# Probabilities scaled on GpSimd, and attention outputs written already transposed

## The chip, the cores and the metric

One core of a Trainium2 chip runs the whole program. TensorE (PE in the profile), VectorE (DVE), ScalarE (ACT), GpSimd (POOL) and SyncE (SP, which only issues transfers here) each run their own instruction stream strictly in the order in which the program wrote it and meet at semaphores. The metric is the device time of the program in microseconds, the median of several runs.

## The reference, cut to what matters

The input is 8 sequences of 256 tokens with 128 features. A small dilated attention with a layer norm makes the stream `x`; then come two layers, each a windowed attention and a gated feed-forward; then a last layer norm of the sum. The part that the change touches is the attention of a layer: 8 heads of 64 features, queries and keys normalised and rotated, windows of 64 tokens that look at themselves and at the window before.

```python
q = l2norm(q) * qs
k = l2norm(k) * ksc
q, k = rotary_xpos(q, k)
sim = einsum('bhwid,bhwjd->bhwij', bq * 8.0, look_around(bk))
attn = softmax(where(mask, -big, sim), axis=-1)
out = einsum('bhwij,bhwjd->bhwid', attn, look_around(bv))
x = x + out @ wo
h = layernorm(shift_token(x)) * lg + lb
a, g = split(h @ w1 + b1)
x = x + (a * gelu(g)) @ w2 + b2
```

The softmax division may be done on the probabilities or, since it is one number for each query and head, on the output of the product with V.

## The kernel before, in words

There are 16 steps: 2 layers times 8 sequences. A step handles the 256 tokens of one sequence as two tiles `t` of 128 tokens. The steps are software-pipelined: each engine runs a function `body(u, norm)` once for each `u`, and in one pass works at the same time on step `u` (projections, rotation, norms of queries and keys), step `p = u-1` (scores, softmax, tile 0's attention), step `o = u-2` (tile 1's attention, the output projection, the layer norm) and step `f = u-3` (the feed-forward). The last passes, with `norm` set, also do the final layer norm of the sequence `b`. Nothing is planned by a scheduler: the order of the calls inside `body`, engine by engine, is the order of the work.

One step's attention goes like this. PE writes the scores of a tile to PSUM (`scores`, L671 to L689). DVE takes the row maximum of all 8 heads (`row_max`, L1210) and forms the bias (`nbias`, L1214). ACT takes the exponentials head by head with their row sums, in two halves of four heads (`exps`, L912), into `probs` and `psums`. PE transposes the probabilities (`transpose_p`, L706), ACT or DVE copies them to `probsT` (L953, L1231), and PE multiplies them with V (`attend`, L723 to L731): the probabilities are the stationary operand, V the moving one, and the result lies in the bank `bank_o` with the queries on the partitions. DVE inverts the sums (`invert_sums`, L1237) and multiplies the output by them while it copies it to `o_sb` (`normalize_o`, L1247). PE transposes `o_sb` (`transpose_o`, L743), ACT copies that to `oT` (`copy_oT`, L928), and PE multiplies it with `wo` (`project_o`, L752). DVE adds the residual (`add_attention`, L1259, into `x_parts`); SP then moves half of the features one token on (L409 to L412), and DVE reads the result for the layer norm (`statistics`, L1274, then `ve`; `normalize_h2`, L1289).

Three orders matter below.

- PE, second half of a pass: `transpose_q(p,1)`, `transpose_k(p,1)`, `ffn_down(f)` (L793), `transpose_o(o,1)`, `project(u,1,0)`, `project(u,1,1)` (L625), `project_o(o,1)`, `project(u,1,2)`, `transpose_p(p,0,*)`, `scores(p,1)`, `transpose_h(u+1)`, `attend(p,0)`; the next pass begins with `transpose_q(u,0)`, `transpose_k(u,0)`, `transpose_o(p,0)`, `transpose_h2`, `transpose_p(p,1,0)`, `project_o(p,0)`, two thirds of `ffn_up` (L780), `transpose_p(p,1,1)`, the rest of `ffn_up`, and the next `scores(.,0)`. `ffn_down` writes to `bank_o`, the bank in which `attend` leaves its result, so it has to wait until that result has been taken out.
- ACT, from the first exponentials: `exps(p,0,0)`, `squares_of(u,0,0)` (L904), `copy_v(u,0)` (L935), `copy_qT(p)` (L919), `squares_of(u,0,1)`, `copy_oT(o,1)`, `exps(p,0,1)`, and so on.
- POOL: `add_rotated(u,0,*)` (L476, into `qrot` and `krot`), `normalize_k(u,0)` (a power, L484, then a product, L489), `add_rotated(u,1,0)`, with `norm` a power for the final norm (L509), `reciprocal_deviation(o)` (L495, from `ve` to `rstd`), `add_rotated(u,1,1)`, the sum `x1b` (L522), `normalize_k(u,1)`.

The DVE order can be read from its rows: row maximum of tile 0, rotations, `kT`, `add_ffn` (L1322), sums of squares (L1191), rotation, `add_attention(o,1)`, rotation, statistics, row maximum of tile 1, `normalize_o(p,0)`, `normalize_h2(o)`, `copy_qT(u)` (L1219), `copy_h2T` (L1298), `copy_kT(u,0)` (L1225), `round_h2T` (L1303), `scale_of_q`, `rest_of_h2T` (L1307), `copy_paT` (L1231), and so on to `gate` (L1315) of the next pass.

Of the kernel before, what the change touches and what calls it, by code (L numbers as in the profile page):

```python
# [12 lines left out]
P = 128  # L13
# [49 lines left out]
def build(nc, x, wqkv, q_scale, k_scale, wo, ln_g, ln_b, w1, b1, w2, b2,  # L63
          c_rotary, c_mask, c_ident, c_group, out):
    with ExitStack() as ctx:  # L65
# [96 lines left out]
        o_sb = sb("o_sb", [P, INNER])  # L162
# [101 lines left out]
        s_pa, s_pb = sem2("s_pa"), sem2("s_pb")  # L264
        s_paT_ps, s_pbT_ps, s_paT, s_pbT = sem2("s_paT_ps"), sem2("s_pbT_ps"), sem2("s_paT"), sem2("s_pbT")
        s_o_ps, s_rsum, s_o = sem2("s_o_ps"), sem2("s_rsum"), sem2("s_o")
        s_oT_ps, s_oT, s_wo_ps, s_x1 = sem2("s_oT_ps"), sem2("s_oT"), sem2("s_wo_ps"), sem2("s_x1")
# [178 lines left out]
        def _(pool):  # L446
# [45 lines left out]

            def reciprocal_deviation(n):
                pool.wait_ge(s_ve, n + 1)
                nc.gpsimd.tensor_tensor(rstd[:, :], ve[:, :], minus_half[:, 0:TILES], ALU.pow).then_inc(s_rstd, 1)  # L495

            def body(u, norm):
                o, b = u - 2, u - LAST_NORM
                if exists(u):
                    add_rotated(u, 0, 0)  # L500
                    add_rotated(u, 0, 1)
                    normalize_k(u, 0)
# [10 lines left out]
                if exists(u):  # L513
                    add_rotated(u, 1, 1)
                if exists(o):
# [3 lines left out]
                    if exists(o - 1):  # L519
# [4 lines left out]
                                                [P, TILES, 2, DIM // 2]), ALU.add).then_inc(s_x1b, 1)  # L524
                if exists(u):
# [13 lines left out]
        def _(pe):  # L539
# [151 lines left out]
            def transpose_p(n, t, half):  # L691
                bank = (bank_t0, bank_t1)[half if t else 1 - half]
                pe.wait_ge((s_pa, s_pb)[half][t], n + 1)
# [7 lines left out]
                elif exists(n - 1):  # L701
                    pe.wait_ge(s_oT[1], n)
# [6 lines left out]
            def attend(n, t):  # L709
# [18 lines left out]
                if t == 0:  # L728
                    for h in range(HEADS):
                        cols = slice(DH * h, DH * h + DH)  # L730
                        last = nc.tensor.matmul(bank_o[0:64, cols], probsT[0:64, SLOT[h], 0:64], V0[0:64, cols],  # L731
# [728 lines left out]
```

## Time and profile before

| what | value |
|---|---|
| time, median of 3 runs | 475.76 us (475.63 to 477.57) |
| the profiled execution's own time | 478.31 us |
| its span, first to last instruction | 476.5 us |
| mean granted TensorE clock | 0.93 of full speed |
| busy: PE, DVE, ACT, POOL | 400.5, 400.1, 312.7, 252.4 us |

Busy time is that of an engine's own instructions; matmuls are pipelined and overlap, so a PE that is called busy isn't a PE at its peak. The profiled execution took 1.8 us more than its span and 2.55 us more than the median of the plain runs.

### The profile page before, as it was taken

The numbers are of one execution on the slowest core, as the hardware profiler recorded it, in microseconds if no ns is written. First come the engines' busy times: TensorE is split into PE (matmuls) and PEld (weight loads), VectorE is DVE, ScalarE is ACT, GpSimd is POOL, SyncE is SP. The second block draws the span as 40 slices with busy tenths as digits, with TensorE's granted clock in tenths as the row PEclk, the third lists the DMA queues.
The fourth block names the chain that finished last, engine by engine and source line by source line (L and its number), as shares of the span: only waits on it lengthen the run. The fifth ranks groups of instructions, "written<-read, shape, count | busy, mean of one in ns | idle before, by whom it ended". The sixth has DMA issues, their size and how long they took to land. (4 is left out here: it accounts for less than half of the span.)

```text
span 476.5 us, 12971 instructions
## 1 busy us (share of the span) xinstructions
PE 400.5 (84%) x4296; PEld 331.1 (69%) x4296; DVE 400.1 (84%) x959; ACT 312.7 (66%) x871; POOL 252.4 (53%) x194
## 2 busy tenths in 40 slices
PE   1556866697989999999999999998989898998854
PEld 0445653476777878787878878786878787877744
DVE  1899937889898988989898989897999999996654
ACT  1443233466768878787787978796777777877521
POOL 0350107858464748474748475657484848573110
PEclk9966557799999999999999999999999999999887
DMA  8720022001041101011120111310202020101000
GB/s 184 243 70 1 16 52 77 1 35 48 27 103 40 49 34 50 33 50 47 36 71 29 60 38 44 103 45 30 66 27 66 27 66 27 57 29 57 7 17 23
DMA packets 28088, 24.82 MB, mean 52 GB/s; under 512 B 9589, under 2 KB 21023, under 8 KB 28063
## 3 DMA queue, kind: packets, MB, share of 16 engines
q1 hardware_dynamic: 28063, 24.50, 17.7%
q8 instruction: 14, 0.23, 0.2%
q14 instruction: 11, 0.09, 0.1%
HBM read 5.97 MB, written 1.05 MB: 15 GB/s over the span
## 5 line engine op out<-in xcount | busy, mean ns | idle before, releaser
L912 ACT ACTIVATE probs<-banks,nbias,sc 128x128 f32<-128x128 f32 x256 | 113.9, 463 | 72.3 <-DVE nbias L1214 72.3
L484 POOL TENSOR_TENSOR rnorm<-ssf,minus_half 128x16 f32<-128x16 f32 x32 | 93.4, 2920 | 108.3 <-DVE ssf L1198 108.3
L476 POOL TENSOR_TENSOR qrot<-rot_c,rot_s 128x512 f32<-128x512 f32 x32 | 40.7, 1272 | 36.0 <-DVE rot_s L1182 36.0
L912 ACT ACTIVATION_READ_ACCUMULATOR probs<-banks,nbias,sc 128x1 f32 x256 | 53.7, 210 | 0.0
L625 PE MATMUL banks<-wqkv_hi,hT_hi 128*128 128x512 f32 (+1 forms) x96 | 44.0, 458 | 6.5 <-ACT squares L904 4.1
L1179 DVE TENSOR_TENSOR rot_c<-banks,rot_tab 128x512 f32<-128x512 f32 x64 | 43.8, 684 | 1.8 <-PE banks L625 1.7
L1182 DVE TENSOR_TENSOR rot_s<-banks,rot_tab 128x512 f32<-128x512 f32 x64 | 43.5, 680 | 0.0
L706 PE MATMUL banks<-ident,probs 128*128 128x128 f32 x256 | 37.8, 281 | 5.2 <-ACT probs L912 4.2
L1191 DVE TENSOR_REDUCE ss<-squares 128x16 f32<-128x1024 f32 x32 | 38.8, 1212 | 2.7 <-ACT squares L904 2.3
L476 POOL TENSOR_TENSOR krot<-rot_c,rot_s 128x512 f32<-128x512 f32 x32 | 40.7, 1273 | 0.0
L904 ACT ACTIVATE squares<-banks 128x512 f32<-128x512 f32 x64 | 38.0, 602 | 3.5 <-DVE rot_s L1182 3.5
L1210 DVE TENSOR_REDUCE smax<-banks 128x8 f32<-128x1024 f32 x32 | 38.8, 1213 | 1.4 <-PE banks L685 1.4
L625 PE MATMUL banks<-wqkv_lo,hT_hi 128*128 128x512 f32 (+1 forms) x96 | 39.4, 411 | 0.0
L625 PE MATMUL banks<-wqkv_hi,hT_lo 128*128 128x512 f32 (+1 forms) x96 | 39.0, 407 | 0.0
L706 PEld LDWEIGHTS banks<-ident,probs 128*128 128x128 f32 x256 | 29.9, 144 | 11.4 <-ACT probs L912 7.2
L960 ACT ACT_TABLE_LOAD x29 | 37.2, 1283 | 0.5
L752 PE MATMUL banks<-wo_sb,oT 128*128 128x128 f32 (+1 forms) x256 | 36.4, 287 | 0.7 <-ACT oT L928 0.7
L723 PE MATMUL banks<-V,probsT 128*64 128x64 f32 x512 | 36.7, 225 | 0.0
L752 PEld LDWEIGHTS banks<-wo_sb,oT 128*128 128x128 f32 x256 | 33.6, 199 | 4.4 <-issue 1.6
L723 PEld LDWEIGHTS banks<-V,probsT 128*64 128x64 f32 x512 | 32.2, 138 | 5.4 <-issue 5.4
L685 PE MATMUL banks<-kT,qT 64*64 64x128 f32 x512 | 36.0, 280 | 0.0
L489 POOL TENSOR_TENSOR knorm<-krot,rnorm 128x512 f32<-128x512 f32 x32 | 33.8, 1057 | 2.5
(118 smaller groups left out, 1075.1 us busy)
## 6 DMA issues: line engine op xcount, KB each, us to landing
V<-V_next SPq DMA_DIRECT2D x32, 256.0 KB, 2.3
xs<-X SPq DMA_DIRECT2D x16, 128.0 KB, 2.1
Vmix<-V_next SPq DMA_DIRECT2D x16, 128.0 KB, 2.4
Vmix<-V SPq DMA_DIRECT2D x16, 128.0 KB, 2.4
wqkv_sb<-in_L_ffn_wqkv_dram SPq DMA_DIRECT2D x2, 768.0 KB, 8.2
a_xv<-in_L_attn_x_dram SPq DMA_DIRECT2D x4, 256.0 KB, 7.2
X<-a_xn SPq DMA_DIRECT2D x8, 128.0 KB, 2.6
out_dram<-wqkv_sb SPq DMA_DIRECT2D x8, 128.0 KB, 1.8
```

The source lines that it names most:

```text
L476: nc.gpsimd.tensor_tensor((qrot, krot)[which][t][:, :], rot_c[t][:, which, :], rot_s[t][:, which, :], ALU.add).then_inc((s_qrot, s_krot)[w ...
L484: nc.gpsimd.tensor_tensor(rnorm[t][:, :], ssf[:, :], minus_half[:, :], ALU.pow).then_inc(s_rnorm[t], 1)
L625: last = nc.tensor.matmul(bank[:, :], h[:, P * t:P * t + P], w[:, bass.ds(layer(n), 1), which, :].rearrange("p o n -> p (o n)"), start=(i ...
L706: last = nc.tensor.transpose(bank[:, P * j:P * j + P], probs[t][:, 4 * half + j, :], ident[:, :])
L723: last = nc.tensor.matmul(bank_o[64:P, cols], probsT[:, SLOT[h], 64:P], (V1 if t else V0)[:, cols], start=True, stop=True)
L752: last = nc.tensor.matmul(bank_o[:, 0:DIM], oT[:, j, :], wo_sb[:, bass.ds(layer(n), 1), j, :].rearrange("p o n -> p (o n)"), start=(j == 0 ...
L904: nc.scalar.activation(squares[:, which, :], (bank_q, bank_k)[which][:, :], ACT.Square).then_inc(done[t], 1)
L912: last = nc.scalar.activation(probs[t][:, h, :], bank_s[:, half, P * (h % 4):P * (h % 4) + P], ACT.Exp, bias=nbias[t][:, h:h + 1], scale=s ...
L1179: nc.vector.tensor_tensor(heads(rot_c[t][:, which, :]), heads(bank[:, :]), table[:, :, 2 * which, :].broadcast_to([P, HEADS, DH]), ALU.mult)
L1182: nc.vector.tensor_tensor(heads(rot_s[t][:, which, :]).rearrange(half, s=2), heads(bank[:, :]).rearrange(half, s=2)[:, :, ::-1, :], table[ ...
L1191: nc.vector.tensor_reduce(ss[:, :], squares[:, :, :].rearrange("p w (h d) -> p (w h) d", d=DH), AX.X, ALU.add).then_inc(s_ss[t], 1)
L1210: nc.vector.tensor_reduce(smax[t][:, :], bank_s[:, :, :].rearrange("p a (h j) -> p (a h) j", j=P), AX.X, ALU.max).then_inc(s_smax[t], 1)
```

## The change: what it does

The probabilities are multiplied by their inverse sums before they are transposed. DVE inverts the sums of each half of a tile by itself (four small reciprocals in a step in place of two), and GpSimd multiplies each half, 128 partitions by 4 heads by 128 keys, in place (`normalize_p`, four in a step). `transpose_p` now waits for GpSimd and not for ACT. In `attend` the operands change places: V is stationary, the transposed probabilities are moving, and the result comes out with the features on the partitions, which is what `project_o` needs. So `normalize_o`, `transpose_o` and the tile `o_sb` are gone, `copy_oT` copies `bank_o` at once, and `ffn_down` waits for that copy in place of `normalize_o`. Tile 0's queries of both windows are now multiplied in one matmul of 128 columns for each head.

```diff
+            def normalize_p(n, t, half):
+                pool.wait_ge((s_ra, s_rb)[half][t], n + 1)
+                slots = slice(4 * half, 4 * half + 4)
+                nc.gpsimd.tensor_tensor(probs[t][:, slots, :], probs[t][:, slots, :],
+                                        rsums[t][:, slots].unsqueeze(2).broadcast_to([P, 4, P]), ALU.mult
+                                        ).then_inc((s_pna, s_pnb)[half][t], 1)
...
             def body(u, norm):
-                o, b = u - 2, u - LAST_NORM
+                p, o, b = u - 1, u - 2, u - LAST_NORM
                 if exists(u):
                     add_rotated(u, 0, 0)
                     add_rotated(u, 0, 1)
+                if exists(p):
+                    normalize_p(p, 0, 0)
+                    normalize_p(p, 0, 1)
+                if exists(u):
                     normalize_k(u, 0)
...
                 if exists(u):
                     add_rotated(u, 1, 1)
+                if exists(p):
+                    normalize_p(p, 1, 0)
                 if exists(o):
                     pool.wait_ge(s_x1[0], o + 1)
...
+                if exists(p):
+                    normalize_p(p, 1, 1)
                 if exists(u):
                     normalize_k(u, 1)
...
             def transpose_p(n, t, half):
-                pe.wait_ge((s_pa, s_pb)[half][t], n + 1)
+                pe.wait_ge((s_pna, s_pnb)[half][t], n + 1)
...
-                    for h in range(half, HEADS, 2):
-                        cols = slice(DH * h, DH * h + DH)
-                        last = nc.tensor.matmul(bank_o[64:P, cols], probsT[:, SLOT[h], 64:P],
-                                                (V1 if t else V0)[:, cols], start=True, stop=True)
-                        if t == 1:
-                            last = nc.tensor.matmul(bank_o[0:64, cols], probsT[:, SLOT[h], 0:64], Vmix[:, cols],
+                for j in range(BLOCKS):
+                    for queries, values in (((slice(0, P), V0),) if t == 0 else
+                                            ((slice(0, 64), Vmix), (slice(64, P), V1))):
+                        for odd in range(2):
+                            h = 2 * j + odd
+                            last = nc.tensor.matmul(bank_o[64 * odd:64 * odd + 64, P * j + queries.start:P * j + queries.stop],
+                                                    values[:, DH * h:DH * h + DH], probsT[:, SLOT[h], queries],
                                                     start=True, stop=True)
...
-            def transpose_o(n, t):
...
             def ffn_down(n):
                 if exists(n + 2):
-                    pe.wait_ge(s_o[1], n + 2)
+                    pe.wait_ge(s_oT[1], n + 2)
...
             def copy_oT(n, t):
-                act.wait_ge(s_oT_ps[t], n + 1)
+                act.wait_ge(s_o_ps[t], n + 1)
...
-                nc.scalar.activation(oT[:, :, :].rearrange("p a b -> p (a b)"), bank_t0 if t else bank_o, ACT.Copy
+                nc.scalar.activation(oT[:, :, :].rearrange("p a b -> p (a b)"), bank_o, ACT.Copy
...
+            def invert_sums(n, t, half):
+                dve.wait_ge((s_pa, s_pb)[half][t], n + 1)
                 if exists(n - 1):
-                    dve.wait_ge(s_o[t], n)
-                nc.vector.reciprocal(rsums[t][:, :], psums[t][:, :]).then_inc(s_rsum[t], 1)
+                    dve.wait_ge((s_pna, s_pnb)[half][t], n)
+                slots = slice(4 * half, 4 * half + 4)
+                nc.vector.reciprocal(rsums[t][:, slots], psums[t][:, slots]).then_inc((s_ra, s_rb)[half][t], 1)
-
-            def normalize_o(n, t):
...
                     add_ffn(f)
+                if exists(p):
+                    invert_sums(p, 0, 0)
                 if exists(u):
                     sum_squares(u, 0)
                     rotate(u, 1, 0)
+                if exists(p):
+                    invert_sums(p, 0, 1)
                 if exists(o) and not ending(u):
                     add_attention(o, 1)
...
                     copy_kT(u, 0)
+                if exists(p):
+                    invert_sums(p, 1, 0)
                 if exists(o):
                     round_h2T(o)
...
                 if exists(p):
+                    invert_sums(p, 1, 1)
                     copy_paT(p)
```

## Rows read from the trace of the kernel before

**Rows 1.** Window of one period: us; busy us of PE, PEld, DVE, ACT, POOL; clock

```profile
245.66:268.37 22.71, 21.75 (x254) 18.41 (x248) 20.31 (x46) 18.30 (x54) 14.27 (x11) 1.00 0.14 43
```

**Rows 2.** Timeline of DVE: row maxima of tile 0 (start, duration in us, instruction)

```profile
133.33 1.22 DVE L1210 TENSOR_REDUCE smax<-banks 128x8 f32<-128x1024 f32 x1
...
314.91 1.22 DVE L1210 TENSOR_REDUCE smax<-banks 128x8 f32<-128x1024 f32 x1
...
433.52 1.23 DVE L1210 TENSOR_REDUCE smax<-banks 128x8 f32<-128x1024 f32 x1 [0.23 <-PE banks L685]
```

**Rows 3.** Timeline of DVE, one steady period (in brackets the idle time before)

```profile
246.84 1.21 DVE L1210 TENSOR_REDUCE smax<-banks 128x8 f32<-128x1024 f32 x1
...
252.13 0.43 DVE L1322 TENSOR_TENSOR X<-banks,mask 128x256 f32 x1 [0.25 <-PE banks L793]
...
255.11 0.29 DVE L1259 TENSOR_TENSOR x_parts<-banks,X 128x128 f32<-128x128 f32 x1
...
256.52 0.19 DVE L1237 RECIPROCAL rsums<-psums 128x8 f32<-128x8 f32 x1
...
258.21 0.49 DVE L1274 BATCH_NORM_STATS2 st<-x_parts 128x6 f32<-128x128 f32 x2 [1.46 <-DMA x_parts<-x_parts]
...
260.41 0.88 DVE L1214 SCALAR_TENSOR_TENSOR nbias<-smax,sc 128x8 f32<-128x8 f32 x1
261.21 0.68 DVE L1247 TENSOR_TENSOR o_sb<-banks,rsums 128x512 f32<-128x512 f32 x1
261.81 0.59 DVE L1289 TENSOR_SCALAR h2n<-x_parts,mv,rstd 128x128 f32<-128x128 f32 x2
262.32 0.68 DVE L1219 COPY qT<-banks 128x512 f32<-128x512 f32 x1
...
264.05 0.28 DVE L1303 CAST h2T_hi<-h2T 128x256 fp32r<-128x256 f32 x1
```

**Rows 4.** Timeline of ACT, same period: the copy of the output

```profile
252.50 0.60 ACT L928 ACTIVATE oT<-banks 128x512 f32<-128x512 f32 x1 [0.32 <-PE banks L743]
```

**Rows 5.** Timeline of PE, the same and the preceding period

```profile
240.54 0.66 PE L706 MATMUL banks<-ident,probs 128*128 128x128 f32 x4 [0.35 <-ACT probs L912]
...
245.89 0.49 PE L685 MATMUL banks<-kT,qT 64*64 64x128 f32 x5
...
250.46 1.50 PE L793 MATMUL banks<-w_sb,wqkv_sb 114*128 114x128 f32 x12
251.84 0.63 PE L743 MATMUL banks<-ident,o_sb 128*128 128x128 f32 x4
...
258.09 1.15 PE L723 MATMUL banks<-V,probsT 128*64 128x64 f32 x16
...
260.24 0.66 PE L645 MATMUL banks<-ident,qrot 128*128 128x128 f32 x4
```

**Rows 6.** Timeline of POOL, the same period

```profile
253.97 2.91 POOL L484 TENSOR_TENSOR rnorm<-ssf,minus_half 128x16 f32<-128x16 f32 x1 [1.29 <-DVE ssf L1198]
...
260.00 1.27 POOL L476 TENSOR_TENSOR krot<-rot_c,rot_s 128x512 f32<-128x512 f32 x1
```

**Rows 7.** Groups by line and shape (busy us, mean ns, idle before)

```profile
L489 POOL TENSOR_TENSOR knorm<-krot,rnorm 128x512 f32<-128x512 f32 x32 | 33.8, 1057 | 2.5
L509 POOL TENSOR_TENSOR f_rstd<-f_ve,minus_half 128x2 f32<-128x2 f32 x8 | 5.7, 711 | 17.3 <-DVE f_ve L1344 17.3
```

**Rows 8.** Timelines of POOL and DVE in a period with the final norm

```profile
378.37 1.27 POOL L476 TENSOR_TENSOR krot<-rot_c,rot_s 128x512 f32<-128x512 f32 x1
...
378.97 1.44 DVE L1289 TENSOR_SCALAR h2n<-x_parts,mv,rstd 128x128 f32<-128x128 f32 x2
```

**Rows 9.** Timeline of PE around its longest idle time of the stage

```profile
331.61 1.11 PE L743 MATMUL banks<-ident,o_sb 128*128 128x128 f32 x4 [2.21 <-DVE o_sb L1247]
```

**Rows 10.** Windows of PE there (us, busy, granted clock, DMA share, GB/s)

```profile
332.00:332.50 0.50, 0.50 (x4) 0.50 0.00 0
...
334.50:335.00 0.50, 0.50 (x4) 0.54 0.00 0
```

More of the change, by code:

```diff
@@ L161, in build @@
         Vmix = sb("Vmix", [P, INNER])
-        o_sb = sb("o_sb", [P, INNER])
         oT = sb("oT", [P, BLOCKS, P])
@@ L264, in build @@
         s_pa, s_pb = sem2("s_pa"), sem2("s_pb")
+        s_ra, s_rb, s_pna, s_pnb = sem2("s_ra"), sem2("s_rb"), sem2("s_pna"), sem2("s_pnb")
         s_paT_ps, s_pbT_ps, s_paT, s_pbT = sem2("s_paT_ps"), sem2("s_pbT_ps"), sem2("s_paT"), sem2("s_pbT")
-        s_o_ps, s_rsum, s_o = sem2("s_o_ps"), sem2("s_rsum"), sem2("s_o")
-        s_oT_ps, s_oT, s_wo_ps, s_x1 = sem2("s_oT_ps"), sem2("s_oT"), sem2("s_wo_ps"), sem2("s_x1")
+        s_o_ps, s_oT, s_wo_ps, s_x1 = sem2("s_o_ps"), sem2("s_oT"), sem2("s_wo_ps"), sem2("s_x1")
         s_h2 = sem("s_h2")
@@ L700, in transpose_p @@
                     pe.wait_ge(s_kT[1], n + 1)
-                elif exists(n - 1):
-                    pe.wait_ge(s_oT[1], n)
                 else:
@@ L720, in attend @@
                     pe.wait_ge((s_paT, s_pbT)[half][t], n + 1)
-                    for h in range(half, HEADS, 2):
-                        cols = slice(DH * h, DH * h + DH)
-                        last = nc.tensor.matmul(bank_o[64:P, cols], probsT[:, SLOT[h], 64:P],
-                                                (V1 if t else V0)[:, cols], start=True, stop=True)
-                        if t == 1:
-                            last = nc.tensor.matmul(bank_o[0:64, cols], probsT[:, SLOT[h], 0:64], Vmix[:, cols],
-                                                    start=True, stop=True)
[L728 to L731, printed above, removed]
-                                                start=True, stop=True)
-                last.then_inc(s_o_ps[t], 1)
-            def transpose_o(n, t):
-                bank = bank_t0 if t else bank_o
-                pe.wait_ge(s_o[t], n + 1)
-                if t == 1 and exists(n + 1):
-                    pe.wait_ge(s_qT[1], n + 2)
-                elif t == 1:
-                    pe.wait_ge(s_paT[1], n + 1)
-                for j in range(BLOCKS):
-                    last = nc.tensor.transpose(bank[:, P * j:P * j + P], o_sb[:, P * j:P * j + P], ident[:, :])
-                last.then_inc(s_oT_ps[t], 1)
+                for j in range(BLOCKS):
[5 more added lines that the diff above has]
+                                                    values[:, DH * h:DH * h + DH], probsT[:, SLOT[h], queries],
+                                                    start=True, stop=True)
+                last.then_inc(s_o_ps[t], 1)
             def project_o(n, t):
                 pe.wait_ge(s_oT[t], n + 1)
-                pe.wait_ge(s_o[t], n + 1)
                 if t == 1 and exists(n - 1) and exists(n + 1):
@@ L803, in body @@
                     transpose_k(p, 0)
-                if exists(o):
-                    transpose_o(o, 0)
                 if exists(f):
@@ L815, in body @@
                     ffn_up(f, 1)
-                    transpose_o(o, 1)
                     ffn_up(f, 2)
@@ L840, in body @@
                     ffn_down(f)
-                if exists(o):
-                    transpose_o(o, 1)
                 if exists(u):
@@ L1356, in body @@
                 p, o, f, b = u - 1, u - 2, u - 3, u - LAST_NORM
-                if exists(o):
-                    invert_sums(o, 1)
                 if ending(u):
-                    normalize_o(o, 1)
                     gate(f, (0, 1))
@@ L1367, in body @@
                     row_max(p, 0)
-                if exists(o) and not ending(u):
-                    normalize_o(o, 1)
                 if exists(u):
@@ L1384, in body @@
                 if exists(p):
-                    invert_sums(p, 0)
                     scale_of_q(p, 1)
@@ L1395, in body @@
                     row_max(p, 1)
-                    normalize_o(p, 0)
                 if exists(o) and not ending(u):
```

14 lines of the change are left out of this document (removed).

## The prediction

> **What bounds the kernel now.** I read the busy times of one steady period first. Of 22.71 us PE is busy 21.75 and DVE 20.31, ACT 18.30, GpSimd only 14.27 [rows 1]; the reader should see two engines near their limit and one with room, which is what makes the change look good. Then the row maxima of tile 0, as the mark M of a period: eight periods of 22.70 between 133.33 and 314.91, and five with the final norm in the 118.61 up to 433.52 [rows 2]. Then the timelines of one period, engine by engine, with M = 246.84 [rows 3 to 6]: each engine works its list in order, so what counts is not how busy an engine is but when each result is asked for. Two idle times of DVE are the ones to see: 0.25 before `add_ffn`, for `ffn_down`, and 1.46 before the statistics, for the shifted rows [rows 3].
>
> **What the change removes.** On DVE two `normalize_o`, 0.60 each from start to next start (261.21 to 261.81) [rows 3]; two more reciprocals come, 0.19 each, so DVE saves 0.8 to 0.9 a period. On PE two `transpose_o`, 0.63 each [rows 5]; and `attend(p,0)`, which took 2.15 (258.09 to 260.24) [rows 5]. Its new form streams 8 heads of 128 columns with two heads side by side; no row shows it. It lies between half of that, 1.07, since two halves of the array then work at once, and 2.15; I take 1.1. PE saves some 2.3 a period. All of it is worth something only if PE and DVE don't wait longer elsewhere, and there I find two new waits.
>
> **First wait: `ffn_down` behind the copy of the output.** `ffn_down(f)` needs `bank_o` free. Before, DVE took the result out early and `ffn_down` ran at 250.46, M + 3.62 [rows 5]. Now it waits for `copy_oT(o,1)`, and that is far back in ACT's list: behind four exponentials of tile 0, two squares and two copies. In the trace this copy started at 252.50 after 0.32 of idle time, so ACT could reach it at 252.18 and finish it, 0.60 later, at 252.78: M + 5.94 [rows 4]. Removing the transposes before it gains just that 0.32. So `ffn_down` starts 2.3 later. Queued behind it on PE are the projections of tile 1, `project_o`, and the transposes of the probabilities; behind its result on DVE `add_ffn`, which followed `ffn_down`'s start by 1.67 (252.13): M + 7.61 in place of M + 5.29. The first `normalize_o` lies ahead of that wait, so its 0.60 only lengthens it.
>
> **Second wait: the layer norm behind GpSimd's list.** From `add_ffn` DVE took 2.98 to `add_attention` (255.11) [rows 3]; two reciprocals of 0.19 [rows 3] come into this stretch, and the second, for `normalize_p(p,0,1)`, ends at 7.61 + 2.98 + 0.38 = M + 10.97. GpSimd then multiplies. No row shows this operation; `knorm` has the same number of elements and the same kind of broadcast, 1.06, and the sums with two full inputs take 1.27 [rows 6, 7]; I take 1.06, the form it is nearest to, with 1.27 as the upper bound and, since the operand is in place, 1.0 as the lower one. Behind it in the list are `normalize_k(u,0)`, which before could start at 253.97 (M + 7.13), `add_rotated(u,1,0)` and the power that makes `rstd`. From the start of the first to the start of what follows `rstd` took 6.03 (253.97 to 260.00) [rows 6]. So `rstd` comes at 10.97 + 1.06 + 6.03 = M + 18.06, where it came at M + 13.2. DVE asks for it earlier: the statistics follow `add_attention` by 3.10 (the shifts), M + 14.07, and the rest up to `normalize_h2` took 3.00 (258.21 to 261.21) [rows 3]: M + 17.1 at the latest. DVE waits 1 to 2 us; the second `normalize_o`, which stood just there, saves nothing.
>
> **A third cost, which depends on a lock.** When `rstd` ends, GpSimd goes straight on to `krot` (1.27) [rows 6], and DVE, woken by the same event, issues `h2n` behind it. In the period shown `h2n` took 0.59 for both tiles; in one with the final norm it started 0.60 into a `krot` and took 1.44 [rows 3, 8]. In the same way `nbias`, eight elements wide, took 0.88 and ended at 261.29, where `krot` ended at 261.27 [rows 3, 6]. So I let `h2n` wait out `krot`: 18.06 + 1.27 and some 0.35 for the last tile, M + 19.68; by the undisturbed row it would be M + 18.6.
> The Trainium skill (SBUF — State Buffer, Who interferes with whom) says that VectorE's second port pair is also GpSimd's only one, an exclusive lock that an operation in a two-port mode, or one with two SBUF inputs against a reading GpSimd, holds or awaits for a whole instruction. By that rule the period has the extra 1.0 every time, by the undisturbed row never; the 0.88 and the 1.44 side with the rule.
>
> **Up to the next M.** From `copy_qT` to `round_h2T` took 1.73 (262.32 to 264.05) [rows 3]; with the reciprocal of the first half of tile 1, 0.19, M + 21.60. GpSimd multiplies: 22.66. PE needed 5.84 from these transposes to the end of the next scores (240.54 to 246.38) [rows 5]: M + 28.50. Hand-overs between engines, some hundredths each at six places, I estimate at 0.2: 28.7. DVE's own work up to there fits beside PE's.
> PE now idles about 3 us before `h2n` and 2.5 more before the transposes. In the trace, after 2.21 of idle time, the granted clock was 0.50 from 332.0 and 0.54 in the last half microsecond before 335, the lower level (1.2 GHz), and four transposes took 1.11 in place of 0.63 [rows 5, 9, 10]. Low for 3 us or a little more costs 0 (all of it in idle time) to 1.7; I take 0.8. A steady period is then 29.5, against 22.70.
>
> **The sum.** Eight periods at +6.8: 54.4. In the five with the final norm its power, 0.71 [rows 7], also stands ahead of `rstd`: 5 x 30.2 = 151 against 118.6: 32.4. The two periods ahead of 133.33 lack `ffn_down`, and the first of them the layer norm: half the price, 6.8. Start, end and the last two passes, in which GpSimd has little to do: 0. Sum 93.6, on the profiled execution's own 478.31 (its span 476.5 and 1.8 around it): 572. The median of the plain runs lies 2.55 below that execution: 569.
>
> **The rivals.**
> - *Faster: the new waits are covered.* If `copy_oT` and `rstd` came when asked, DVE would stay the bound with 0.85 less a period; 16 times that is 14, so 462. For it speak GpSimd's 8 us of idle time in a period [rows 1]; against it both in-order lists. It decides at `ffn_down`: the copy would have to be done by about M + 3.6, and ACT isn't through its exponentials and squares before M + 5.3 [rows 4]. 3 in 100, and 2 more for a time within 0.5%, which is about what a measurement of this kernel can tell from no change.
> - *Only ACT's order costs; GpSimd is in time.* Then `h2n` starts at about M + 16.7 and ends 0.59 later; with 1.92, 1.06, 5.84 and 0.2 the period is 26.3, +3.6: 13 x 3.6 + 3.6 on 475.8 is 526. It needs GpSimd 1.4 us sooner than its rows allow. 8 in 100.
> - *Both waits, but neither the lock nor the lower clock.* 29.5 less 1.0 and 0.8: 27.7, 13 x 1.8 less: 545. The one disturbed `h2n` and the one idle time shown speak against it, but both may not recur in each period. 18 in 100.
> - *The clock stays low for most of each period.* PE's last stretch of 5.84 and its 1.5 of `ffn_down` then take up to twice as long; at half of that loss, 3.7 in place of 0.8, the period is 32.4: 607. The clock in the trace came back while PE worked on [rows 10]. 9 in 100.
> The Trainium skill (TensorE: Matmul & The Clock Gate, Part 1) has the slow clock as the default that activity lifts; the 0.50 after 2.21 of idle time agrees.
>
> **Numbers.** 6 in 10 for my forecast, 552 to 596, with 569 the likeliest: its lower end is without most of the clock's price and part of the lock's, its upper one with 1.7 for the clock and 1.27 for each of the two products in the chain, 1.3 a period and 17 in all, and a little lost at the lower clock elsewhere. The range from 530 to 596 leaves out the two small cases below it and the low clock above it, some 2 in 10. Faster by over 0.5% 0.03, within it 0.02, slower 0.95.
>
> **What the profile would show.** Right: `ffn_down` waits for `oT` about 2 us in each period; `h2n` waits for `rstd`, and takes over 1 us; `transpose_p(p,1,0)` waits for GpSimd; `attend(p,0)` takes about 1.1; periods near 29.5 with a granted clock well under 1.00 in some windows; GpSimd busy up by 64 x 1.06 = 68 us. Wrong: if the power of `normalize_k(u,0)` starts before M + 10, or `ffn_down` before M + 5, the sum falls with it. What would most likely mislead me is a term counted in the chain that in truth lies beside another one, since the whole forecast is one chain of eight links.

## The result, and the profile after

| | before | after |
|---|---|---|
| time, median | 475.76 us | 586.81 us (586.41 to 587.25) |
| ratio to before, 95% interval | | 1.232 [1.229, 1.236] |
| span of the profiled execution | 476.5 us | 584.7 us |
| mean granted clock | 0.93 | 0.83 |
| busy: PE, DVE, ACT, POOL | 400.5, 400.1, 312.7, 252.4 us | 413.9, 409.7, 316.7, 319.6 us |

The change costs 23%. The time lies inside the forecast range of 530 to 596, 17.8 us above the likeliest value of 569. PE is busier than before with less to do, because it runs at the lower clock more often; DVE too, because it is held up inside its instructions: `h2n` and `h2T_lo` together are busy for 41.9 us, where they were for 20.1. Of the runs further down, those of a4 and h1 lay more than 1.5% apart, so their times are given as a span and without a ratio, and the trace of h1 is one of its longer runs.

The marks M again, the row maxima of tile 0 on DVE [rows 2]; the line is L1201 now:

```profile
139.82 1.23 DVE L1201 TENSOR_REDUCE smax<-banks 128x8 f32<-128x1024 f32 x1 [0.51 <-PE banks L699]
...
386.11 1.22 DVE L1201 TENSOR_REDUCE smax<-banks 128x8 f32<-128x1024 f32 x1 [0.51 <-PE banks L699]
...
539.76 1.23 DVE L1201 TENSOR_REDUCE smax<-banks 128x8 f32<-128x1024 f32 x1 [0.51 <-PE banks L699]
```

Eight steady periods take 386.11 - 139.82 = 246.3 us, 30.79 each (forecast 29.5), and the five with the final norm 153.65, 30.73 each (forecast 30.2). One steady period, with the columns of [rows 1], has an average granted clock of 0.83, where before it was 1.00:

```profile
262.94:293.72 30.78, 23.60 (x220) 19.96 (x222) 21.18 (x45) 18.63 (x54) 18.47 (x15) 0.83 0.10 32
```

Now its links, with M = 262.94. First the copy of the output on ACT, which answers to [rows 4], and PE around it [rows 5]:

```profile
268.32 0.63 ACT L919 ACTIVATE oT<-banks 128x512 f32<-128x512 f32 x1
```

```profile
269.00 1.77 PE L789 MATMUL banks<-w_sb,wqkv_sb 114*128 114x128 f32 x12 [1.87 <-ACT oT L919]
...
271.00 0.63 PE L639 MATMUL banks<-wqkv_lo,hT_hi 128*128 x1
```

The copy ends at 268.95 = M + 6.01 (forecast M + 5.94), and `ffn_down` waits for it 1.87. The projection's matmul of 0.63 behind it is one of 0.39 at the full clock, a detail that matters below. The next view is DVE, which answers to [rows 3]:

```profile
270.94 0.42 DVE L1300 TENSOR_TENSOR X<-banks,mask 128x256 f32 x1 [2.78 <-PE banks L789]
...
273.98 0.17 DVE L1229 RECIPROCAL rsums<-psums 128x4 f32<-128x4 f32 x1
```

```profile
281.18 1.54 DVE L1267 TENSOR_SCALAR h2n<-x_parts,mv,rstd 128x128 f32<-128x128 f32 x2 [0.53 <-POOL rstd L501]
...
284.37 0.17 DVE L1229 RECIPROCAL rsums<-psums 128x4 f32<-128x4 f32 x1
...
284.75 1.22 DVE L1285 TENSOR_TENSOR h2T_lo<-h2T,h2T_hi 128x256 fp32r<-128x256 f32 x1
...
293.72 1.23 DVE L1201 TENSOR_REDUCE smax<-banks 128x8 f32<-128x1024 f32 x1 [0.51 <-PE banks L699]
```

`add_ffn` waits 2.78 and starts at M + 8.00 (forecast 7.61). `h2n` waits 0.53 for `rstd` and then takes 1.54 where it took 0.59 [rows 3]. `h2T_lo`, a subtraction between buffers, takes 1.22, where its mean in the kernel before was 0.45. GpSimd's list shows why, and answers to [rows 6]:

```profile
274.23 1.04 POOL L495 TENSOR_TENSOR probs<-probs,rsums 128x512 f32<-128x512 f32 x1 [1.66 <-DVE rsums L1229]
...
280.43 0.71 POOL L501 TENSOR_TENSOR rstd<-ve,minus_half 128x2 f32<-128x2 f32 x1
281.11 1.26 POOL L475 TENSOR_TENSOR krot<-rot_c,rot_s 128x512 f32<-128x512 f32 x1
284.61 1.08 POOL L495 TENSOR_TENSOR probs<-probs,rsums 128x512 f32<-128x512 f32 x1 [2.23 <-DVE rsums L1229]
```

The second product starts at M + 11.29 and takes 1.04 (forecast 10.97 and 1.06), `rstd` ends at M + 18.20 (18.06), `krot` runs from 281.11 to 282.37 over the first half of `h2n`, and the first product of tile 1 ends at 285.69 = M + 22.75 (22.66). PE's `attend(p,0)` and its last stretch:

```profile
278.08 1.09 PE L738 MATMUL banks<-probsT,V 128*64 128x128 f32 x16 [0.21 <-ACT probsT L944]
...
282.77 0.44 PE L757 MATMUL banks<-ident,h2n 128*128 128x128 f32 x2 [2.57 <-DVE h2n L1267]
285.74 1.12 PE L718 MATMUL banks<-ident,probs 128*128 128x128 f32 x4 [2.54 <-POOL probs L495]
286.65 1.92 PE L748 MATMUL banks<-wo_sb,oT 128*128 x8
...
290.87 0.60 PE L718 MATMUL banks<-ident,probs 128*128 128x128 f32 x4
```

```profile
283.00:284.00 1.00, 0.21 (x2) 0.00 (x0) 1.00 (x3) 1.00 (x6) 0.00 (x0) 0.98 0.00 0
284.00:285.00 1.00, 0.00 (x0) 0.00 (x0) 1.00 (x5) 0.98 (x5) 0.39 (x1) 0.50 0.00 0
...
288.00:289.00 1.00, 1.00 (x6) 1.00 (x6) 0.64 (x3) 0.00 (x0) 0.00 (x0) 0.50 0.00 0
290.00:291.00 1.00, 1.00 (x8) 1.00 (x7) 0.53 (x3) 0.44 (x1) 0.58 (x1) 0.60 0.00 0
291.00:292.00 1.00, 1.00 (x11) 0.96 (x9) 0.68 (x2) 0.93 (x2) 1.00 (x1) 1.00 0.00 0
```

PE waits 2.57 for `h2n` and 2.54 for the product. The granted clock is at the lower level (0.50, 1.2 GHz) from 284 on, still while PE works from 285.74, and back at 1.00 only from 291. So the four transposes take 1.12 (0.66 in [rows 5]), and from the product's end to the next row maximum there are 8.03 us, where the forecast had 5.84 + 0.2 + 0.8 = 6.84.

The page's groups (busy us, mean ns of one, idle time before and its main releaser) confirm GpSimd's added load, forecast as 68:

```profile
L495 POOL TENSOR_TENSOR probs<-probs,rsums 128x512 f32<-128x512 f32 x64 | 67.0, 1047 | 98.2 <-DVE rsums L1229 98.2
```

### The profile page after: what moved, and what is told of

Read it like the earlier page. It is cut to its first block, busy times and chain, and to the rows that moved or that the text cites. A ratio compares the mean times of both kernels' runs of the same rounds, so it can differ in the third digit from the quotient of the medians.

```text
span 584.7 us, 12251 instructions
## 1 busy us (share of the span) xinstructions
PE 413.9 (71%) x3912; PEld 340.3 (58%) x3912; DVE 409.7 (70%) x959; ACT 316.7 (54%) x871; POOL 319.6 (55%) x258
## 4 chain that ended last, share of the span: by engine, by line
PE 32%; POOL 28%; issue 22%; DVE 8%; ACT 6%; DMA 2%; SPq 1%; DVEq 0%; POOLq 0%; ACTq 0%
POOL rnorm L483 9%; PE banks L776 8%; POOL probs L495 6%; PE banks L748 5%; PE banks L718 4%; PE banks L789 4%; POOL qrot L475 4%; POOL krot L475 4%; PE banks L639 2%; POOL rstd L501 2%; PE banks L699 2%; PE banks L593 2%; PE banks L738 2%; ACT probs L903 2%; PE banks L582 2%
## 5 line engine op out<-in xcount | busy, mean ns | idle before, releaser
L495 POOL TENSOR_TENSOR probs<-probs,rsums 128x512 f32<-128x512 f32 x64 | 67.0, 1047 | 98.2 <-DVE rsums L1229 98.2
L718 PE MATMUL banks<-ident,probs 128*128 128x128 f32 x256 | 47.0, 320 | 47.6 <-POOL probs L495 47.6
L718 PEld LDWEIGHTS banks<-ident,probs 128*128 128x128 f32 x256 | 34.8, 164 | 56.2 <-POOL probs L495 54.1
L934 ACT ACTIVATE wqkv_sb<-banks,b_sb 114x256 f32<-114x256 f32 (+1 forms) x48 | 22.7, 473 | 74.2 <-PE banks L776 72.6
L639 PE MATMUL banks<-wqkv_hi,hT_hi 128*128 128x512 f32 (+1 forms) x96 | 48.0, 500 | 7.5 <-ACT squares L895 5.5
L748 PEld LDWEIGHTS banks<-wo_sb,oT 128*128 128x128 f32 x256 | 48.7, 275 | 2.8 <-issue 0.8
L748 PE MATMUL banks<-wo_sb,oT 128*128 128x128 f32 (+1 forms) x256 | 49.3, 357 | 0.6 <-DVE X L1300 0.6
L926 ACT ACTIVATE V_next<-banks 128x512 f32<-128x512 f32 x32 | 19.1, 595 | 55.5 <-PE banks L639 55.5
L789 PE MATMUL banks<-w_sb,wqkv_sb 114*128 114x128 f32 (+1 forms) x192 | 27.5, 294 | 26.4 <-ACT oT L919 25.8
L1201 DVE TENSOR_REDUCE smax<-banks 128x8 f32<-128x1024 f32 x32 | 39.0, 1219 | 9.2 <-PE banks L699 9.2
L789 PEld LDWEIGHTS banks<-w_sb,wqkv_sb 114*128 114x128 f32 (+1 forms) x192 | 23.8, 197 | 30.2 <-ACT oT L919 29.1
```

Of the source, the lines that this page charges most:

```text
L495: nc.gpsimd.tensor_tensor(probs[t][:, slots, :], probs[t][:, slots, :], rsums[t][:, slots].unsqueeze(2).broadcast_to([P, 4, P]), ALU.mult) ...
L639: last = nc.tensor.matmul(bank[:, :], h[:, P * t:P * t + P], w[:, bass.ds(layer(n), 1), which, :].rearrange("p o n -> p (o n)"), start=(i ...
L718: last = nc.tensor.transpose(bank[:, P * j:P * j + P], probs[t][:, 4 * half + j, :], ident[:, :])
L748: last = nc.tensor.matmul(bank_o[:, 0:DIM], oT[:, j, :], wo_sb[:, bass.ds(layer(n), 1), j, :].rearrange("p o n -> p (o n)"), start=(j == 0 ...
L789: last = nc.tensor.matmul(bank_o[:, DIM * t:DIM * t + DIM], gated[0:size, c, P * t:P * t + P], w2_sb[0:size, bass.ds(layer(n), 1), c, :].r ...
L1201: nc.vector.tensor_reduce(smax[t][:, :], bank_s[:, :, :].rearrange("p a (h j) -> p (a h) j", j=P), AX.X, ALU.max).then_inc(s_smax[t], 1)
```

## The experiments

Each kernel is the changed one with the edit shown, unless it says otherwise. T is the mean of the eight steady periods, from the row maxima as above.

| run | edit in words | median us | ratio to before [95%] | T |
|---|---|---|---|---|
| before | | 475.8 | | 22.70 |
| the change | | 586.8 | 1.232 [1.229, 1.236] | 30.79 |
| a1 | no division | 532.1 | 1.114 [1.106, 1.121] | 27.29 |
| a2 | copy ahead on ACT | 557.9 | 1.167 [1.159, 1.174] | 28.40 |
| a3 | `krot` behind the products | 579.0 | 1.211 [1.203, 1.219] | 29.99 |
| a4 | PE kept busy, one stretch | 572.5 to 581.9 | | 29.77 |
| a5 | no division, copy ahead | 489.9 | 1.028 [1.024, 1.032] | 23.99 |
| a6 | PE kept busy, both stretches | 570.6 | 1.199 [1.194, 1.205] | 29.07 |
| a7 | a5, and PE kept busy | 476.0 | 0.999 [0.996, 1.002] | 22.93 |
| b1 | four steps moved | 520.7 | 1.092 [1.085, 1.098] | 26.19 |
| b2 | b1, and PE kept busy | 495.8 | 1.037 [1.032, 1.042] | 24.53 |
| h1 | new form for tile 0 alone | 504.4 to 513.5 | | 25.32 |
| h2 | h1, sums held until `h2n` | 489.3 | 1.026 [1.021, 1.030] | 23.32 |
| h3 | h1, sums held until `h2T_lo` | 500.3 | 1.047 [1.043, 1.051] | 24.02 |

**a2: the first wait.**

```diff
+                if exists(o):
+                    copy_oT(o, 1)
                 if exists(p):
                     exps(p, 0, 0)
...
-                if exists(o):
-                    copy_oT(o, 1)
```

> The changed kernel with one step of ACT moved: the copy of tile 1's output is issued ahead of the exponentials of tile 0 in place of behind them. All of the computation stays. Theory (a chain in which the copy is the first link and GpSimd the second): ffn_down starts about 3.7 to 4.2 us after the row maximum of tile 0 in place of 6.1, everything behind it moves up by as much, the period is some 28.5 in place of 30.8, total near 555 (550 to 562). Rival (the chain hangs on GpSimd alone, the copy is hidden beside it): 583 to 590, with ffn_down early and rstd as late as before.

Measured 557.9 and T = 28.40. PE and DVE in one period, M = 253.51:

```profile
257.54 1.50 PE L789 MATMUL banks<-w_sb,wqkv_sb 114*128 114x128 f32 x12
```

```profile
259.20 0.42 DVE L1300 TENSOR_TENSOR X<-banks,mask 128x256 f32 x1 [0.48 <-PE banks L789]
```

`ffn_down` starts at M + 4.03 at the full clock (1.50, after 1.77 in the change), `add_ffn` at M + 5.69, 2.31 earlier, and the period is 2.39 shorter: the delay of the copy goes through the whole chain nearly one to one. The rival, a copy hidden beside GpSimd's work, falls.

**a1: no division at all.** All calls of `invert_sums` and `normalize_p` go, and the transposes wait for ACT.

```diff
-                pe.wait_ge((s_pna, s_pnb)[half][t], n + 1)
+                pe.wait_ge((s_pa, s_pb)[half][t], n + 1)
```

> The changed kernel without the softmax's division: the four small reciprocals on DVE and the four multiplications on GpSimd are left out (so the output is not divided by the sums), and the transposes of the probabilities wait for the exponentials directly. ACT's order is kept, so the copy of tile 1's output still stands behind four exponentials. Theory (two waits, the copy on ACT and the products on GpSimd, with the lower clock behind them): the second wait and the lock on h2n lose their cause, the first stays, some 24.4 us a period in place of 30.8, total near 500 (495 to 510). Rival 1 (GpSimd's products are the only loss): 470 or less. Rival 2 (ACT's order makes all of the loss, GpSimd is in time anyway): 575 or more.

Measured 532.1, between the cases, and T = 27.29 in place of 24.4: without the division, half of the loss is gone (54.7 us of 111); ACT's order costs more by itself than I had it. One period, M = 243.09, on PE and DVE:

```profile
249.15 2.42 PE L781 MATMUL banks<-w_sb,wqkv_sb 114*128 114x128 f32 x12 [1.87 <-ACT oT L911]
```

```profile
251.74 0.42 DVE L1292 TENSOR_TENSOR X<-banks,mask 128x256 f32 x1 [3.43 <-PE banks L781]
...
260.24 0.88 DVE L1197 SCALAR_TENSOR_TENSOR nbias<-smax,sc 128x8 f32<-128x8 f32 x1
261.04 1.07 DVE L1259 TENSOR_SCALAR h2n<-x_parts,mv,rstd 128x128 f32<-128x128 f32 x2
```

`ffn_down` waits 1.87 for the copy, falls into the lower clock and takes 2.42 in place of 1.50, so `add_ffn` starts at M + 8.65 and not at M + 7.6. `nbias` (0.88) and `h2n` (1.07) are still held up by GpSimd's sums, and from the end of `h2n` to the next row maximum there are 8.30 us. My figure had counted none of that. The forecast's own rival for this case, ACT's order alone, came to 526.

**a3: the lock.** `krot` moves behind the products of tile 1.

```diff
-                if exists(u):
-                    add_rotated(u, 1, 1)
                 if exists(p):
                     normalize_p(p, 1, 0)
...
                 if exists(u):
+                    add_rotated(u, 1, 1)
                     normalize_k(u, 1)
```

> The changed kernel with one step of GpSimd moved: the last sum of the rotation (krot, which follows rstd at once and runs beside DVE's h2n) is issued behind the products of tile 1 in place of ahead of them. All of the computation stays. Theory (h2n is held up by krot): h2n takes about 0.6 us in place of 1.54, the first product of tile 1 is not reached later, and the period loses about 1.0, total near 573 (568 to 578). Rival (h2n is long for another reason, such as its own wait or the clock): h2n stays near 1.5 and the total is 583 or more. A third outcome, h2n short and the total unchanged, would say that the late krot holds up something behind it.

```profile
306.72 0.60 DVE L1266 TENSOR_SCALAR h2n<-x_parts,mv,rstd 128x128 f32<-128x128 f32 x2 [0.68 <-POOL rstd L501]
```

`h2n` takes 0.60 after much the same wait for `rstd`. So `krot` was what held it. The steady period gains 0.80 of the 0.94. In the profiled execution the thirteen periods together get 9.8 us shorter and the span 9.3; the median falls by 7.8, to 579.0, 1.0 above the expected span.

**a4 and a6: the clock.** PE transposes the identity while it would idle, and nobody reads the result; a4 does it 16 times behind `transpose_h2`, a6 20 times ahead of it and 16 times behind.

```diff
+                    pe.wait_ge(s_k_sq[1], (f + 3) if exists(f + 2) else STEPS)
+                    for j in range(20):
+                        nc.tensor.transpose(bank_k[:, P * (j % 2):P * (j % 2) + P], ident[:, :], ident[:, :])
                     transpose_h2(f)
+                    pe.wait_ge(s_oT[0], o + 1)
+                    for j in range(16):
+                        nc.tensor.transpose(bank_o[:, P * (j % 4):P * (j % 4) + P], ident[:, :], ident[:, :])
                     transpose_p(o, 1, 0)
```

> The changed kernel with 16 transposes of the identity on PE, written into the bank of the output and read by nobody, between the transposes of h2 and those of tile 1's probabilities, where PE otherwise idles. All of the computation stays. Theory (the last stretch of the period is long, 7.95 us, because PE has idled ahead of it and is granted the lower clock): the clock is higher in that stretch, it takes near 6.0, and the period loses 1 to 2 us in spite of the added work, total 555 to 573. Rival (the stretch is long for another reason, such as waits for DVE, GpSimd or ACT): no gain, 585 to 600.

> The changed kernel with 20 transposes of the identity ahead of the transposes of h2 and 16 behind them, in both idle stretches of PE before the end of the period; nobody reads them. All of the computation stays. The first try, with 16 in the second stretch only, came too late: the clock had already fallen in the first one, and the filling ran at the lower level and past the arrival of the products. Theory (the last stretch is long by the lower clock): the clock stays at 1.00 from the transposes of q on, the stretch from the first product of tile 1 to the row maximum takes about 6.0 in place of 8.0, the period some 28.8, total 557 to 566. Rival (the stretch is long for another reason): the clock is high, the stretch stays near 8, total 585 or more.

a4 missed: 572.5 to 581.9. The clock had already fallen in the idle time ahead of `h2n`, so its 16 transposes took 3.62 and ran past the arrival of the product:

```profile
279.94 3.62 PE L805 MATMUL banks<-ident 128*128 128x128 f32 x16
283.35 1.06 PE L718 MATMUL banks<-ident,probs 128*128 128x128 f32 x4
```

a6 fills both stretches. PE in one period, M = 287.45, and windows of the granted clock in the same stretch:

```profile
308.02 1.91 PE L810 MATMUL banks<-ident 128*128 128x128 f32 x16
310.72 0.66 PE L718 MATMUL banks<-ident,probs 128*128 128x128 f32 x4 [0.79 <-POOL probs L495]
```

```profile
308.00:310.00 2.00, 1.93 (x18) 1.69 (x16) 2.00 (x7) 1.98 (x9) 0.41 (x1) 1.00 0.00 0
310.00:312.00 2.00, 1.28 (x12) 1.28 (x13) 1.62 (x3) 1.11 (x2) 2.00 (x3) 1.00 0.00 0
```

Now the fillers run at full speed, the transposes of the probabilities take 0.66, and from the product's end (310.63 on GpSimd) to the next row maximum (316.37) there are 5.74 us in place of 8.03. That is the 5.84 of the kernel before to a tenth: the lower clock is the whole difference and costs 2.3 a period in this stretch. T is 1.72 shorter and not 2.3, since the copy on ACT ends 0.60 later after M here (M + 6.61); the total of 570.6 stands 4.6 above the expected span, of which 3.3 lie behind the last of the marks M; what costs them isn't shown.

**a5 and a7: what the new form is worth without its waits.** a5 is a1 and a2 together; a7 adds 14 of the fillers ahead of `transpose_h2`.

> The changed kernel without the softmax's division (reciprocals and multiplications left out, so the output is not divided by the sums) and with the copy of tile 1's output ahead of the exponentials on ACT: both waits are gone and only the new form of the products with V is left. Theory (the new form itself saves time, and the two waits with the lower clock behind them make the whole loss): a steady period under the 22.70 of the kernel before, total 455 to 466. Rival 1 (the new form, V as the stationary side, costs time by itself): 480 or more. Rival 2 (the period is held by another chain, so that PE's and DVE's savings are worth nothing): 470 to 479.

> The changed kernel without the division and with the copy ahead (as in the run of 489.9 us), and 14 transposes of the identity on PE ahead of the transposes of h2, read by nobody. The division is left out of the computation. Theory (the time that the new form takes off PE, 1.1 in the products of tile 0 and 0.6 in the transposes, becomes idle time just ahead of h2n, and the clock falls there, which costs more than was saved): the clock stays at 1.00, the stretch from the end of h2n to the next row maximum takes about 6.7 in place of 8.07, the period some 22.6 in place of 24.0, total 468 to 476. Rival (the stretch is long for another reason): 485 or more.

a5 missed my figure of 455 to 466 by 24: with the division free and the copy early, the new form is still 2.8% slower than the old one. One period of each, with the columns of [rows 1], a5 first:

```profile
230.58:254.51 23.93, 20.89 (x220) 17.81 (x222) 19.77 (x41) 18.57 (x54) 14.25 (x11) 0.93 0.13 41
```

```profile
226.96:249.67 22.71, 21.20 (x238) 17.91 (x234) 19.45 (x42) 18.17 (x54) 14.29 (x11) 1.00 0.14 43
```

In a5 PE is busy for 20.89 where it was for 21.75 [rows 1], DVE for 19.77 where it was for 20.31, and the period is 1.2 longer. The saved work lay just ahead of `h2n`: `attend(p,0)` and the transposes of the output had kept PE at work there. Without them PE idles 1.90, and the clock falls a moment later (windows of a5):

```profile
245.00:246.00 1.00, 0.00 (x0) 0.00 (x0) 1.00 (x2) 0.52 (x3) 1.00 (x2) 1.00 0.49 191
...
248.00:249.00 1.00, 1.00 (x7) 1.00 (x6) 1.00 (x5) 1.00 (x6) 0.00 (x0) 0.50 0.00 0
...
251.00:252.00 1.00, 1.00 (x12) 1.00 (x10) 0.96 (x2) 0.72 (x3) 0.00 (x0) 1.00 0.00 0
```

With 1.69 us of useless work put back (a7) the clock stays at 1.00, the stretch from `h2n` to the next row maximum goes from 8.07 to 7.03, and the time falls by 13.9 to that of the kernel before, and no further. So even with a free division, no late copy and the full clock, the new form gains nothing in this order of the lists. The period isn't PE's or DVE's busy time: without the fillers PE is busy for some 19.5 of the 22.71, DVE for 19.45. What is left to set it is the chain from M through `ffn_down`, the shift, the layer norm and the next scores. In a7 that chain has lost `normalize_o` (0.60), but `h2n` now meets GpSimd's sum `x1b` (1.08 in place of 0.59), and `add_ffn` starts at M + 5.51, where it started at M + 5.29. So `h2n` ends at M + 15.68, where it ended at M + 15.56 [rows 3], and with the 7.03 behind it the period is 22.71 again.

**b1 and b2: the whole change with its lists in another order.** The copy ahead, `krot` behind the products, the reciprocals of tile 0 ahead of `add_ffn` and behind `sum_squares`, the first of tile 1 right behind `copy_qT`; b2 adds 12 and 6 fillers.

```diff
+                if exists(p):
+                    invert_sums(p, 0, 0)
                 if exists(f):
                     add_ffn(f)
-                if exists(p):
-                    invert_sums(p, 0, 0)
                 if exists(u):
                     sum_squares(u, 0)
-                    rotate(u, 1, 0)
                 if exists(p):
                     invert_sums(p, 0, 1)
+                if exists(u):
+                    rotate(u, 1, 0)
```

> The changed kernel with four steps moved and nothing else changed: the copy of tile 1's output ahead of the exponentials, krot behind the products of tile 1, the reciprocals of tile 0 ahead of the sum of the FFN and behind the sums of squares, the first reciprocal of tile 1 right behind the copy of q. Theory (the loss is made of waits that follow from the order of the lists): rstd at about M + 14.5 in place of 18.2, h2n takes 0.6, the period is 23.3 to 25.2, total 485 to 510. Rival (GpSimd's products cost their 4.2 us a period wherever they stand): above 530.

> The whole change with its four steps moved as in the run of 520.7 us, and with 12 and 6 transposes of the identity on PE ahead of and behind the transposes of h2, read by nobody. All of the computation stays. Theory (what is left of the loss in that run is about half the lower clock): the last stretch loses 1.0 to 1.5 us, the period is some 24.7 in place of 26.0, total 500 to 508. Rival (the rest of the loss is GpSimd's alone): 515 or more.

b1 gains 66 us and ends 10.7 above the upper end that I gave; `rstd` ends at M + 14.7 and `h2n` takes 0.60, as expected, but the sum ahead of `rstd` now meets `ve`, and the reciprocal of tile 1, moved up, waits for ACT. DVE and GpSimd of b1, M = 244.47:

```profile
254.64 0.16 DVE L1194 TENSOR_SCALAR sc<-rnorm 128x8 f32<-128x8 f32 x1
...
257.15 1.21 DVE L1259 TENSOR_TENSOR ve<-ve,mv 128x2 f32<-128x2 f32 x1
...
261.63 0.18 DVE L1228 RECIPROCAL rsums<-psums 128x4 f32<-128x4 f32 x1 [0.82 <-ACT probs L902]
...
263.00 0.70 DVE L1194 TENSOR_SCALAR sc<-rnorm 128x8 f32<-128x8 f32 x1
```

```profile
253.09 2.91 POOL L483 TENSOR_TENSOR rnorm<-ssf,minus_half 128x16 f32<-128x16 f32 x1
...
257.07 1.27 POOL L475 TENSOR_TENSOR qrot<-rot_c,rot_s 128x512 f32<-128x512 f32 x1
...
262.89 0.78 POOL L532 TENSOR_TENSOR mask<-x_parts,b_sb 128x256 f32<-128x256 f32 x1
```

`ve`, two numbers a partition, takes 1.21 while GpSimd forms `qrot`, and `sc` takes 0.70 beside the sum `x1b` (named `mask` in the row), 0.16 at 254.64. b2 gains 25 more by the clock (mean granted 0.92 to 0.97 in its runs, 0.85 to 0.86 in those of b1), and its 495.8 is 4 below the expected span. This is the best that I got of the change with all of its computation: 3.7% slower than before.

**h1 to h3: the new form for tile 0 alone.** Starting from the kernel before: tile 0 as in the change, tile 1 with `normalize_o` and `transpose_o` as before, and `reciprocal_deviation(o)` ahead of `add_rotated(u,1,0)`. h2 adds one wait on GpSimd between these two, and h3 the same for `s_h2T`, which `rest_of_h2T` sets, the subtraction behind the rounding of `h2T`:

```diff
                     reciprocal_deviation(o)
+                    pool.wait_ge(s_h2n, o + 1)
                 if exists(u):
                     add_rotated(u, 1, 0)
                     add_rotated(u, 1, 1)
```

> Tile 0 in the new form (products on GpSimd, V stationary, no transposes of the output), tile 1 in the old form (output divided on DVE and transposed), and the power for rstd ahead of the rotation sums of tile 1 on GpSimd; all of the computation stays. Theory (the change is good where nothing in the chain waits for GpSimd, and bad where the chain does): ffn_down as early as in the kernel before, no wait for the products of tile 1, a period of about 22.2, total 465 to 474. Rival (any product on GpSimd ahead of the layer norm's power holds up h2n): a period of 23.5 or more, total 487 or more.

> The kernel with tile 0 in the new form and tile 1 in the old, and one wait more: GpSimd starts the two rotation sums of tile 1 only when h2n is done. All of the computation stays. Theory (in the run without that wait h2n took 2.50, since each of its two instructions waited out one of the two sums, and PE, idle meanwhile, lost its clock): h2n takes 0.6 and ends near M + 15.3, the period is 22.2 to 22.6, total 467 to 476. Rival (h2n was long for another reason, or the held sums come too late for the next period): 490 or more.

> Tile 0 in the new form, tile 1 in the old, as in the run of 489.3 us, but GpSimd starts the two rotation sums of tile 1 only when the rounding of h2T is done (in that run they ran beside it: the cast took 1.07 in place of 0.28 and the FFN's first product came late). All of the computation stays. Theory (the sums cost DVE a whole wait wherever one of its operations between SBUF buffers meets them, and DVE's next ones work on PSUM): no operation of DVE ahead of the FFN's first product is held up, the period is some 22.0 to 22.5 against 22.70 in the kernel before, total 462 to 474. Rival (the sums, now 4 us later, delay GpSimd's list into the next period, or hold up another operation): 480 or more.

All three missed, each at one more place where DVE and GpSimd meet. `h2n` in h1, then GpSimd's two sums beside it; `h2n` and the cast in h2; `x_parts` in h3:

```profile
250.18 2.50 DVE L1302 TENSOR_SCALAR h2n<-x_parts,mv,rstd 128x128 f32<-128x128 f32 x2 [0.50 <-POOL rstd L503]
```

```profile
250.11 1.26 POOL L477 TENSOR_TENSOR qrot<-rot_c,rot_s 128x512 f32<-128x512 f32 x1
251.33 1.26 POOL L477 TENSOR_TENSOR krot<-rot_c,rot_s 128x512 f32<-128x512 f32 x1
```

```profile
244.49 0.60 DVE L1303 TENSOR_SCALAR h2n<-x_parts,mv,rstd 128x128 f32<-128x128 f32 x2 [0.34 <-POOL rstd L503]
...
246.74 1.07 DVE L1317 CAST h2T_hi<-h2T 128x256 fp32r<-128x256 f32 x1
```

```profile
250.65 0.28 DVE L1317 CAST h2T_hi<-h2T 128x256 fp32r<-128x256 f32 x1
...
254.93 0.29 DVE L1273 TENSOR_TENSOR x_parts<-banks,X 128x128 f32<-128x128 f32 x1 [2.17 <-POOL mask L534]
```

In h1 each of the two instructions of `h2n` waits out one of the sums: 2.50. In h2 `h2n` takes 0.60 and is done at M + 14.7, 0.8 earlier than before, but the held sums now meet the cast of `h2T_hi` (1.07 in place of 0.28), `x1b` meets the `sc` behind it (0.69 in place of 0.17), and the gain is gone. In h3 the cast takes 0.28, but `x1b` stands behind the held sums in GpSimd's list, and `add_attention(p,0)` waits 2.17 for it. A fourth order, with `x1b` ahead of the held sums, wasn't tried, so it stays open whether the half change can beat the kernel before; no kernel of this study did.

## Why the prediction was right, and where it missed

**The two waits: right, and sized within 0.4.** The copy at M + 6.01 (5.94), `add_ffn` at M + 8.00 (7.61), the second reciprocal at M + 11.21 (10.97), `rstd` at M + 18.20 (18.06). a2 shows that the first is paid nearly in full (2.39 a period). Of the 0.39 that `add_ffn` was late beyond the forecast, 0.27 is the lower clock (from `ffn_down`'s start to `add_ffn`'s 1.94, forecast 1.67): it fell while `ffn_down` ran, which the forecast didn't allow for at this place. DVE's own wait for `rstd` was mis-sized, 0.53 in place of 1 to 2: the work on PE ahead of `add_attention` ran at the lower clock too, so DVE asked for `rstd` later. That didn't lengthen the chain, which runs over GpSimd there.

**The lock on `h2n`: right.** Its end came at M + 19.78 (19.68), and moving `krot` away brought 0.60. The rule of the Trainium skill (SBUF — State Buffer, Who interferes with whom) that the port pair is held for a whole instruction fits 0.60, 1.54 and 2.50 with none, one and two sums beside it.

**The new price on GpSimd and PE: right.** 1047 ns a product (forecast 1.06), 67.0 us in all (68), `attend(p,0)` 1.09 (1.1).

**The step that was mis-sized: the lower clock in the last stretch.** The sum gave it 0.8 a period, with 1.7 as the upper bound, on the thought that the clock is low "for 3 us or a little more" and about half of that in idle time. It was low for 6.8 us, from 284.0 to 290.8, and 5.1 of these were work. a6 measures the price by itself: 8.03 less 5.74, 2.3 a period, above my bound. That link alone is 8.03 less 6.84, 1.19 a period, 9.5 us over the eight steady periods, and these miss by 10.3. The whole sum of 93.6 fell 14.6 short of the growth of the span, 108.2: of the rest the five periods with the norm give 2.6, start and end, taken at 0, give 2.1, and the two early periods cost 0.5 less than put down. The 2.55 that I took off for the plain runs doesn't recur either: this kernel's profiled execution took 586.44, its median is 586.81. The range held by room that it had for other things: with 1.7 for the clock and nothing else its upper end would have been 569 + 13 x 0.9 = 581, and the rest of it stood for slower products, which didn't come, and for losses elsewhere. The Trainium skill (TensorE: Matmul & The Clock Gate, Part 1) has activity release the throttle; a6, whose clock stays at 1.00 in this stretch while PE does transposes that nobody reads, agrees.

**The rival "faster" was priced too kindly.** It gave 462 if both waits were covered, "DVE would stay the bound with 0.85 less a period". a5 has no product on GpSimd to wait for and the early copy, and takes 489.9; with the clock held, 476.0. That sentence failed: DVE's busy time isn't the bound.

**Where the 111 us went**, in the order in which the runs take it away: the copy ahead 28.9 (586.8 to 557.9), the division with its wait, its lock and the clock lost in that wait 68.0 (to 489.9), the clock lost by the idle PE that remains 13.9 (to 476.0). In another order the shares differ: without the division first it is 54.7, and the copy then 42.2. They are not independent: in a1, without the division but with the late copy, the clock still falls in `ffn_down` (2.42 in place of 1.50) and behind `h2n` (8.30).

## What to carry to other kernels

When a wait is moved from one producer to another, look up how far back the new producer stands in its engine's list, and follow the delay link by link to the next mark; here that gave every link but the last within 0.4 us. Work that goes to an engine with room still has to be placed, so that nothing in the chain waits behind it in that engine's list, and so that its instructions don't run beside operations of DVE that they hold up (moving `krot` away from `h2n` was worth 0.80 a period). And work taken off PE just ahead of a wait can be worth nothing, or less than nothing, as in a7 and a5: price the stretch behind that wait at the lower clock as well, all of it and not only the idle part.

## What the runs showed of the hardware that was not expected

- **Useless work on PE can be worth its time.** 1.69 us of transposes a period that nobody reads took 13.9 us off the kernel (a5 to a7), and 18 transposes a period took 24.9 off b1.
- **A sum or product on GpSimd holds up some of the smallest DVE operations until it ends, a power doesn't.** Beside sums and products of 0.7 to 1.3 us: `ve` (2 elements a partition) 0.16 to 1.21, `sc` 0.16 to 0.70, the cast 0.28 to 1.07, `h2T_lo` 0.42 to 1.22. Beside the power of 2.91 (253.09 to 256.00 in b1) the same `sc` took 0.16, in the rows of b1 above at 254.64. The sums of squares, a reduction over a buffer, took 1.19 beside a product of the changed kernel as elsewhere. The small reciprocals kept their time too (0.16 at 285.89 there, beside `x1b` from 285.65 to 286.55), and so did the operations that read PSUM. The Trainium skill (SBUF — State Buffer, Who interferes with whom) has the pair held for a whole instruction; for the sums and products the traces agree, for the power they don't, and the measurement decides. Why isn't settled here.
